# Position network inside TensorE's waits, row constants by TensorE, masked values on GpSimd, second softmax's tail by quarters

## The chip, the cores and the metric

The kernel runs on one Trainium2 chip, on 8 cores at once. Each core has five engines that work side by side: TensorE (PE, matrix products; its weight loads are shown as PEld), VectorE (DVE), ScalarE (ACT), GpSimd (POOL) and SyncE (SP, which here only issues transfers). Every core takes 4 of the 32 sequences, 128 tokens of width 128. There is no exchange between cores. The time of a run is the device time of the slowest core, in microseconds (us).

## The reference

```python
x = x + attn(cond_moe(x, cond_64))      # softmax over the 16 heads, head width 8
x = x + ffn(cond2(x, mask, cond_64))
# cond_moe: 8 experts, 2 kept by a router; h = leaky(x@w_gate) * (x@w_up); y = h@w_down,
#           plus one shared expert
# cond2: attention, 16 query heads of 64, one key/value head, one null key:
#   q, k = l2norm(q)*q_scale, l2norm(k)*k_scale;  sim = 8 q k^T + bias + causal + mask
#   bias from a small network over relative positions:
#     h = silu(ln(pos@w0 + b0, g0)); h = silu(ln(h@w1 + b1, g1)); bias = h@w2 + b2
#   out = ln(softmax(sim) @ v @ Wout, g_out)
# ffn: 2 loops, each: zn = rmsnorm(z)*norm_w; top 2 of 8 experts by softmax(zn@router);
#   z = z + sum_e w_e * (silu(zn@w1_e) * (zn@w3_e)) @ w2_e
```

## The kernel before

All programs are written out by hand: each engine has its own list of instructions, and semaphores (s for results, d for transfers) are the only order between engines. An instruction that waits holds back everything behind it on its engine. All 128 tokens of a core lie in the 128 partitions or along the free axis, so there is no loop over tiles; the only loops are over 8 experts, over halves (of heads or keys) and over the 2 loops of the expert network.

Order of the work on TensorE: filler products (`warm(n, bank)`, line 282: n products of 128x512 bf16 whose result nobody reads; their counts stand in the table WARM, line 53); the router's logits; the gates products (295); the router's weights spread over partitions (`expert_weights`, 306); ups (315); downs (323), whose end is the semaphore yT_mm. Then line 327, the first layer of the position network from the rows `rel_rows`; queries, keys and values of the first attention (335, 336, 340); its scores (349, sb_mm). Behind the scores stand w1 and wproj centred together (355, 357), Wout centred (362), the second layer of the position network (369 to 375), fillers, the transposes of the probabilities b_prob (403), the values' product (414), the projection (421, 422), the last layer of the position network (427, 430, 442), the second attention's keys and queries (432, 437), norms (396), the transposed keys (446, kdT), the bias products (384, 64 pieces), scores (454), fillers (pT_c), values (464) in two halves of heads with fillers (pT_c2) between, and the output product (473). Then two expert loops: three products per expert (503 high part, 506 with w_lo, 509 with nT_lo), transposes of the hidden rows (522, 531) and down products (538).

VectorE starts with the routing (820 to 845), then centres the three position rows (874 to 879), multiplies hidden rows (885, 892), makes the masked keys kj (896) and values v_b (924), the softmax over heads (905 to 920), and `rel_pre` and `rel_silu` for the position network. The second softmax runs in halves (965 to 1002: scale, bias, maximum, subtract, sum, reciprocal, normalise, transpose). `split_lo(e)` (814) makes the low part of expert e's weights after ScalarE's `split_hi(e)`; split 0 and 1 are made early, 2 to 6 around the second softmax's end, 7 in loop 0 (1075). ScalarE copies products out of PSUM and does exponentials, squares and tanh. GpSimd does powers (`half_rstd`, norms), the first half's normalisation (787) and small sums. SyncE issues all transfers at the start, among them rows (200 KB), a table of row constants already repeated for 128 partitions.

Of the kernel before, what the change touches and what calls it, by code (L numbers as in the profile page):

```python
# [22 lines left out]
P = 128  # L23
SEQ = 32
# [18 lines left out]
HEAD_HALVES = slice(0, CH // 2), slice(CH // 2, CH)  # L43
NEG = -1.0e30
# [8 lines left out]
WARM = {"start": 6, "gates": 3, "ups": 1, "yT": 1, "kj": 1, "b_prob": 2, "oT_b": 1, "xgT": 1, "pT_c": 17, "pT_c2": 7, "z0": 1}  # L53


def offsets(parts):
    at, out = 0, {}
    for name, width in parts:
# [8 lines left out]
    ("b_proj", 1), ("g_norm", 1), ("norm_w", 1), ("g_out", 1), ("q_scale", 1), ("k_scale", 1), ("null_k", 1), ("null_v", 1),  # L67
    ("power", CH // 2)])
REL_AT, REL_W = offsets([("rows", D), ("gains", D), ("b2", CH), ("at_pos", P), ("at_b", P)])
ROW_AT, ROW_W = offsets([("g1", D), ("b_proj_row", D), ("null_k_row", CD),  # L70
                         ("null_v_row", CD), ("null_bias", CH)])
# [4 lines left out]
def constants():  # L76
# [13 lines left out]
    c["power"] = np.full((P, CH // 2), -0.5)  # L90
# [3 lines left out]
def layer_kernel(nc, early, rel_in, gates, ups, downs, qkv, main, rows, x, key_mask, att, w_q, w_outT, w13, w2, out):  # L94
    with ExitStack() as ctx:
# [43 lines left out]
        def att_at(name):  # L139
            return att_sb[:, ATT_AT[name][0]:ATT_AT[name][1]]  # L140

        center, powers = main_at("center"), main_at("power")
# [6 lines left out]
        rel_a, rel_b, rel_c = (sb(f"rel_{n}", [P, D]) for n in "abc")  # L149
# [8 lines left out]
        scrap = sb("scrap", [P, CD])  # L158
        kTb = sb("kTb", [P, NB, 2 * KEYS])
        both_c = sb("both_c", [P, 2, D])  # L160
        w1_c, wproj_c = both_c[:, 0, :], both_c[:, 1, :]
# [13 lines left out]
        kj = sb("kj", [P, NB, AJ, SEQ])  # L175
        v_b = sb("v_b", [P, NB, AG, AJ, AD])
# [33 lines left out]
        names = ("early gates ups main rel_in rows downs x mask qkv att wq woutT w2 out").split()  # L210
# [6 lines left out]
            "rel_sum rel_rows rel_mm rel_copy rel_ss rel_half rel_pre rel_tanh rel_silu rel_bd bias_mm bias key_bias "  # L217

            "null_ss kTb_zero kTb_null k_gain both_mm both_c wc_mm wout_c xT_b x_b w13_hi w13_lo "
# [26 lines left out]
        def values_c(n):  # L246

            c, t = slice(n // 2 * 4, n // 2 * 4 + 4), slice(n % 2 * 2 * SEQ, (n % 2 + 1) * 2 * SEQ)
            return (oT[:, c, t].rearrange("p c (b q) -> p b c q", b=2),
                    ps[:, 4 + n % 2 * 2:6 + n % 2 * 2, 0:P].rearrange("p b (c q) -> p b c q", c=4))  # L250
# [27 lines left out]
        def _(pe):  # L278
# [219 lines left out]
            def w13_high(l, e, between=None):  # L498
                if l == 0:
                    pe.wait_ge(s["w13_lo"], e + 1)  # L500
# [650 lines left out]
```

## Time and profile before

| | us |
|---|---|
| runs: median, lowest, highest | 68.24, 68.18, 69.63 |
| the profiled execution | 68.34 |
| its slowest core (1): from first to last instruction | 66.6 |
| other cores | 63.4 to 66.4 |
| busy on core 1: PE, DVE, ACT, POOL | 60.5, 41.8, 32.0, 14.1 |
| mean granted TensorE clock of core 1 | 1.000 |

The profile shows one execution, on the slowest core unless another is named. Busy times are sums of an engine's instructions. The busy time of PE holds 12.9 us of fillers, 41 of them. The chain of waits is followed back from the last instruction, at each step to what released it. A duration of a product is modelled to its end in the pipeline, so rows of one line overlap. PEclk is the granted clock of TensorE as a share of 2.4 GHz.

### The profile page before, as it was taken

What the parts mean: (1) busy time and instruction counts of PE and PEld (TensorE: products, weight loads), DVE (VectorE), ACT (ScalarE), POOL (GpSimd) and SP (SyncE); (2) the same over time, 40 slices, a digit from 0 to 9 for tenths busy, and PEclk for the clock granted to TensorE, in tenths of its full rate; (3) what the DMA queues carried; (4) which work ended last, traced back from release to release, by engine and by line L of the source; (5) the groups of instructions that cost most, each with busy time, mean ns of one, the idle gap of its engine ahead of it and who ended that gap; (6) DMA issues with size and microseconds to landing.
All of it is one profiled execution on the core that took longest, in us unless ns stands there. A gap on an engine that the chain in (4) does not pass through costs nothing.

```text
span 66.6 us, 1695 instructions; the slowest of 8 cores (63.4 to 66.6 us)
## 1 busy us (share of the span) xinstructions
PE 60.5 (91%) x659; PEld 46.7 (70%) x659; DVE 41.8 (63%) x132; ACT 32.0 (48%) x84; POOL 14.1 (21%) x34
## 2 busy tenths in 40 slices
PE   5992899999999999999969989999999799999950
PEld 1440868986786779895424768786999688889940
DVE  0048002443799771599989798799972079999210
ACT  5220140005478735892539632978632538694300
POOL 4000000002653813459680004300000040000000
PEclk9999999999999999999999999999999999999999
DMA  0879999899999761000000000000000000000001
GB/s 0 101 172 231 270 328 282 305 368 290 253 339 241 248 248 44 0 5 10 0 0 0 10 0 0 5 0 0 0 0 0 0 10 0 0 0 0 0 0 39
DMA packets 3181, 6.33 MB, mean 95 GB/s; under 512 B 483, under 2 KB 1379, under 8 KB 3046
## 3 DMA queue, kind: packets, MB, share of 16 engines
q1 hardware_dynamic: 3174, 6.23, 32.4%
q8 instruction: 5, 0.08, 0.5%
q14 instruction: 2, 0.02, 0.1%
HBM read 6.17 MB, written 0.07 MB: 94 GB/s over the span
## 4 chain that ended last, share of the span: by engine, by line
PE 58%; DVE 21%; DMA 8%; issue 4%; ACT 3%; SPq 1%; DVEq 0%
PE ps L538 11%; DMA gates_sb<-in_gates 8%; PE ps L503 5%; PE ps L282 5%; PE ps L295 4%; PE ps L522 3%; PE ps L506 3%; PE ps L509 3%; PE ps L473 3%; PE ps L315 3%; PE ps L306 3%; PE ps L437 2%; PE ps L323 2%; DVE b_sum L915 2%; DVE c_prob L981 2%
## 5 line engine op out<-in xcount | busy, mean ns | idle before, releaser
L282 PE MATMUL ps<-const-bfloat16-1.0 128*128 128x512 bf16 x41 | 12.9, 442 | 0.8 <-PEq L1144 0.8
L702 ACT ACTIVATE tanh_f<-ps,st_half_t 128x256 f32<-128x256 f32 x16 | 7.1, 471 | 1.9 <-PE ps L509 1.7
L282 PEld LDWEIGHTS ps<-const-bfloat16-1.0 128*128 128x128 bf16 x41 | 4.1, 107 | 5.2 <-issue 2.7
L503 PE MATMUL ps<-w_hi,nT_hi 128*128 128x512 f32 x16 | 6.7, 421 | 0.8 <-ACT nT_hi L609 0.7
L1063 DVE SCALAR_TENSOR_TENSOR h_f<-ps,rt_w,a_f 128x256 f32<-128x256 f32 x16 | 7.0, 480 | 0.0
L506 PE MATMUL ps<-w_lo,nT_hi 128*128 128x512 f32 x16 | 6.4, 402 | 0.0
L1058 DVE SCALAR_TENSOR_TENSOR a_f<-tanh_f,ps 128x256 f32<-128x256 f32 x16 | 6.0, 415 | 0.0
L509 PE MATMUL ps<-w_hi,nT_lo 128*128 128x512 f32 x16 | 5.9, 391 | 0.0
L609 ACT ACTIVATE hT_f<-ps 128x512 f32<-128x512 f32 (+1 forms) x8 | 4.4, 545 | 2.9 <-PE ps L522 1.9
L814 DVE TENSOR_TENSOR w_lo<-w_sb,w_hi 128x512 fp32r<-128x512 f32 x8 | 5.2, 681 | 0.5 <-ACT w_hi L609 0.5
L609 ACT ACTIVATE w_hi<-w_sb 128x512 fp32r<-128x512 f32 x8 | 4.8, 621 | 0.0
L796 POOL TENSOR_TENSOR st_half_t<-st_ms,main_sb 128x1 f32<-128x1 f32 x2 | 1.1, 563 | 16.8 <-DVE st_ms L1046 11.2
L503 PEld LDWEIGHTS ps<-w_hi,nT_hi 128*128 128x128 f32 x16 | 3.0, 188 | 2.0 <-ACT nT_hi L609 1.3
L750 POOL TENSOR_SCALAR rel_stat<-rel_stat 128x1 f32<-128x1 f32 x2 | 0.7, 332 | 16.3 <-ACT rel_b L627 14.6
L538 PE MATMUL ps<-hT_f,w_sb 128*128 128x128 f32 x32 | 4.1, 275 | 0.0
L538 PE MATMUL ps<-w_sb,hT_f 128*128 128x128 f32 x32 | 4.1, 275 | 0.0
L295 PEld LDWEIGHTS ps<-early_sb,gates_sb 128*128 128x128 f32 x10 | 2.2, 328 | 2.3 <-DMA gates_sb<-in_gates 2.3
L538 PEld LDWEIGHTS ps<-hT_f,w_sb 128*128 128x128 f32 x32 | 3.8, 192 | 0.0
L538 PEld LDWEIGHTS ps<-w_sb,hT_f 128*128 128x128 f32 x32 | 3.8, 192 | 0.0
L295 PE MATMUL ps<-early_sb,gates_sb 128*128 128x128 f32 x10 | 2.5, 437 | 1.4 <-DMA gates_sb<-in_gates 1.4
L781 POOL TENSOR_TENSOR rq<-mq,main_sb 128x8 f32<-128x8 f32 x2 | 3.3, 1650 | 1.9 <-DVE mq L952 1.9
L885 DVE TENSOR_TENSOR h_a<-h_a,ps 128x256 f32<-128x256 f32 x2 | 0.8, 420 | 4.5 <-PE ps L306 4.5
(205 smaller groups left out, 122.3 us busy)
## 6 DMA issues: line engine op xcount, KB each, us to landing
w_sb<-in_w SPq DMA_DIRECT2D x8, 256.0 KB, 10.1
w_sb<-in_w SPq DMA_DIRECT2D x1, 1024.0 KB, 13.3
woutT_sb<-in_w_outT SPq DMA_DIRECT2D x1, 512.0 KB, 8.6
wq_sb<-in_w_q SPq DMA_DIRECT2D x1, 512.0 KB, 8.5
gates_sb<-in_gates SPq DMA_DIRECT2D x1, 320.0 KB, 5.1
ups_sb<-in_ups SPq DMA_DIRECT2D x1, 320.0 KB, 6.4
downs_sb<-in_downs SPq DMA_DIRECT2D x1, 320.0 KB, 6.7
rows_sb<-in_rows SPq DMA_DIRECT2D x1, 200.0 KB, 8.6
```

What stands on the lines that cost most here:

```text
L282: pe.matmul(ps[:, bank, :], ones[:, 0:P], ones, start=True, stop=True)
L295: mm = pe.matmul(ps[:, 4 + u // 2, u % 2 * P:(u % 2 + 1) * P], gates_sb[:, u * P:(u + 1) * P], xT, start=True, stop=True)
L503: pe.matmul(ps[:, GU_BANKS[e], :], nT_hi[:], w13_hi[:, e, :], start=True, stop=False)
L506: pe.matmul(ps[:, GU_BANKS[e], :], nT_hi[:], w13_lo[:, e, :], start=False, stop=False)
L509: pe.matmul(ps[:, GU_BANKS[e], :], nT_lo[:], w13_hi[:, e, :], start=False, stop=True).then_inc(s["gu_mm"], 1)
L538: mm = pe.matmul(ps[:, 0, 0:P], *parts, start=False, stop=(e == E - 1 and f == FC - 1))
L609: return act.activation(o, i, ACT.Copy, **k)
L702: act.activation(tanh_f[:, e, :], ps[:, GU_BANKS[e], 0:F], ACT.Tanh, scale=st[l]["half_t"][:]).then_inc(s["tanh_f"], 1)
L781: pool.tensor_tensor(rq[:, v], mq[:, v], powers, ALU.pow).then_inc(s["rq"], 1)
L814: dve.tensor_tensor(w13_lo[:, e, :], w13_sb[:, e, :], w13_hi[:, e, :].bitcast(F32), ALU.subtract).then_inc(s["w13_lo"], 1)
L1058: dve.scalar_tensor_tensor(a_f[:, e, :], tanh_f[:, e, :], 1.0, ps[:, GU_BANKS[e], 0:F], ALU.add, ALU.mult).then_inc(s["a_f"], 1)
L1063: dve.scalar_tensor_tensor(h_f[:, e, :], ps[:, GU_BANKS[e], F:], r["w"][:, e:e + 1], a_f[:, e, :], ALU.mult, ALU.mult).then_inc(s["h_f"], 1)
```

## The change

Position network. The three position rows are centred on VectorE ahead of the routing. Their first product moves from behind the downs to ahead of the gates (bank 7). `rel_pre` moves from VectorE to ScalarE (`rel_scaled`: a copy scaled by half, and tanh of the product itself). The transpose of the first layer stands between ups and downs. w1 is centred on its own behind the downs, once plain and once multiplied by g1, so that the second layer's product yields both forms (256 wide); it stands right behind the scores of the first attention. The third layer stands around the values' product. The bias products are issued in two halves, ahead of the key product and behind the first four queries.

Row constants. The rows transfer goes. The constants come as one row in rel_in, and TensorE spreads them over partitions: g1 and null_k ahead of the gates, the others behind Wout's centring into bank 2, copied by ScalarE (semaphore rows); TensorE waits for that copy and then runs the b_prob fillers in bank 2.

Masked values. ScalarE copies the values to SBUF (v_s), GpSimd multiplies by the mask. The exponents -0.5 are a GpSimd memset. w_lo of experts 6 and 7 is made by GpSimd in loop 0, those of 1 to 3 by VectorE behind the second attention, 4 and 5 within loop 0's routing.

Softmaxes. b_prob is normalised in two halves. The second half of heads of the second softmax is normalised and transposed by quarters, its values and output products follow by quarters, and the first half of the output product stands ahead of the second half's values. Both halves of kTb are written by VectorE.

Fillers: 6, 3, 5, 1, 11, 2, 1 for start, gates, b_prob, oT_b, pT_c, pT_c2, z0; the ones for ups, yT, kj and xgT go.

The core of the diff:

```diff
-WARM = {"start": 6, "gates": 3, "ups": 1, "yT": 1, "kj": 1, "b_prob": 2, "oT_b": 1, "xgT": 1, "pT_c": 17, "pT_c2": 7, "z0": 1}
+WARM = {"start": 6, "gates": 3, "b_prob": 5, "oT_b": 1, "pT_c": 11, "pT_c2": 2, "z0": 1}
-            sp.dma_start(rows_sb[:], rows).then_inc(d["rows"], 16)
...
-            warm(WARM["gates"], 7)
+            pe.wait_ge(d["rel_in"], 16)
+            pe.wait_ge(s["rel_rows"], 2)
+            pe.matmul(ps[:, 7, 0:2 * D], rel_at("at_pos"), rel_rows[:].rearrange("p a n -> p (a n)"), start=True,
+                      stop=True).then_inc(s["rel_mm"], 1)
+            pe.matmul(ps[:, 1, 0:ROWS_FIRST], rel_at("at_b"), rel_at("spread")[:, 0:ROWS_FIRST], start=True,
+                      stop=True).then_inc(s["g1_mm"], 1)
+            warm(WARM["gates"], 2)
...
+            pe.wait_ge(s["rel_silu"], 1)
+            pe.transpose(ps[:, 7, 2 * D:3 * D], rel_c[:], ident[:]).then_inc(s["rel_mm"], 1)
...
+            pe.matmul(ps[:, 6, 0:D], main_at("rel_w1T"), center, start=True, stop=True).then_inc(s["w1_mm"], 1)
...
+            pe.matmul(ps[:, 1, 0:2 * D], rel_at("at_b"), rel_rows[:].rearrange("p a n -> p (a n)"), start=True, stop=False)
+            pe.matmul(ps[:, 1, 0:2 * D], rel_a[:], w1_c[:].rearrange("p a n -> p (a n)"), start=False, stop=True
+                      ).then_inc(s["rel_mm"], 1)
...
+            pe.wait_ge(s["wproj_c"], 1)
+            centre_wout(4, 8).then_inc(s["wc_mm"], 1)
+            pe.wait_ge(s["v_s"], 1)
+            pe.matmul(ps[:, 2, 0:ROW_W - ROWS_FIRST], rel_at("at_b"), rel_at("spread")[:, ROWS_FIRST:], start=True,
+                      stop=True).then_inc(s["rows_mm"], 1)
+            pe.wait_ge(s["rows"], 1)
+            warm(WARM["b_prob"], 2)
...
+            pe.wait_ge(s["rel_silu"], 2)
+            pe.transpose(ps[:, 6, 0:P], rel_c[:], ident[:]).then_inc(s["rel_mm"], 1)
+            pe.matmul(ps[:, 1, 2 * D:2 * D + CH], rel_at("at_b"), rel_at("b2"), start=True, stop=False)
             pe.wait_ge(s["pT_b"], 2)
...
+            pe.wait_ge(s["rel_bd"], 1)
+            bias_mm(0, BIAS_FIRST)
             pe.wait_ge(s["xgT"], 1)
...
             queries(0, 4).then_inc(s["qc_mm"], 1)
+            bias_mm(BIAS_FIRST, SEQ // NB).then_inc(s["bias_mm"], 1)
...
+            values(0, 4)
             warm(WARM["pT_c2"], 2)
             pe.wait_ge(s["oT"], 2)
+            out_mm(0, 4)
+            for i in range(2):
+                pe.wait_ge(s["pT_c"], 2 + i)
+                if i:
+                    pe.wait_ge(s["oT"], 4)
+                values(4 + 2 * i, 6 + 2 * i)
+            pe.wait_ge(s["oT"], 4)
+            out_mm(4, 6)
+            pe.wait_ge(s["oT"], 6)
+            out_mm(6, 8).then_inc(s["out_mm"], 1)
...
+            copy(v_s[:], ps[:, 2, 0:P]).then_inc(s["v_s"], 1)
+            act.wait_ge(s["rel_mm"], 3)
+            act.activation(scrap_d[:], ps[:, 1, 0:D], ACT.Square, accum_out=rel_stat[:, 3:4]).then_inc(s["rel_ss"], 1)
+            act.wait_ge(s["wproj_mm"], 1)
+            copy(wproj_c[:], ps[:, 3, 0:D]).then_inc(s["wproj_c"], 1)
...
             copy(wout_c[:, 0:4, :].rearrange("p c n -> p (c n)"), ps[:, 0, :]).then_inc(s["wout_c"], 1)
+            rel_scaled(1, ps[:, 1, D:2 * D])
...
             copy(wout_c[:, 4:8, :].rearrange("p c n -> p (c n)"), ps[:, 3, :]).then_inc(s["wout_c"], 1)
+            act.wait_ge(s["rows_mm"], 1)
+            copy(rows_sb[:, ROWS_FIRST:], ps[:, 2, 0:ROW_W - ROWS_FIRST]).then_inc(s["rows"], 1)
...
+            pool.tensor_tensor(v_b[:].rearrange("p b g j d -> p (b g) j d"),
...
+            half_rstd(1)
...
+                    for e in (6, 7):
+                        pool.wait_ge(s["w13_hi"], e + 1)
+                        pool.tensor_tensor(w13_lo[:, e, :], w13_sb[:, e, :], w13_hi[:, e, :].bitcast(F32),
+                                           ALU.subtract).then_inc(s["w13_lo_pool"], 1)
...
+            for i, v in enumerate(HEAD_QUARTERS):
+                dve.tensor_tensor(c_prob[:, v], c_prob[:, v], c_inv[:, v].unsqueeze(2).broadcast_to([P, CH // 4, KEYS]),
+                                  ALU.mult).then_inc(s["c_norm_high"], 1)
+                dve.wait_ge(s["c_norm_high"], i + 1)
+                turn(v)
+            for n in (3, 5):
+                dve.wait_ge(s["oc_mm"], n + 1)
+                dve.tensor_scalar(*values_c(n), main_at("null_v"), None, ALU.add).then_inc(s["oT"], 1)
+            for e in range(1, 4):
                 split_lo(e)
...
                     dve.tensor_scalar(o_var[:], ps[:, 1, 0:1], 1.0 / D, LN_EPS, ALU.mult, ALU.add).then_inc(s["o_var"], 1)
+                    split_lo(4)
...
                 route_top(1 + l, 1e-9)
+                if l == 0:
+                    split_lo(5)
-                    if l == 0 and e == 2:
-                        split_lo(7)
```

## Rows read from the trace of the kernel before

**Rows 1.** View of the cores: span and mean granted clock of core 5.

```profile
core 5: 63.9 us, clock 1.000
```

**Rows 2.** Chain of waits, core 1, start to scores: start us, duration us, what.

```profile
1.66 5.13 DMA gates_sb<-in_gates
...
9.34 0.43 PE ps L282
9.76 1.91 PE ps L306 x16
11.67 1.94 PE ps L315 x10
13.61 1.29 PE ps L323 x10
14.90 0.62 PE ps L327 x2
...
17.01 0.59 PE ps L349 x32
```

**Rows 3.** The same chain, core 1, from the attention's transposes to loop 0.

```profile
21.47 0.67 PE ps L403 x4
...
23.52 0.49 PE ps L421 x2
...
24.99 0.22 PE ps L432 x2
...
34.36 0.36 DVE pT_c L1002
...
35.34 1.64 PE ps L282 x7
...
39.40 0.38 ACT nT_hi L609
...
45.29 0.61 DVE w_lo L814
```

**Rows 4.** Chain of waits, core 7, the gates and weight products.

```profile
6.12 2.50 PE ps L295 x10
...
9.06 1.26 PE ps L306 x16
```

**Rows 5.** View of the DMA issues: operation, count, KB, us to landing.

```profile
early_sb<-in_early SPq DMA_DIRECT2D x1, 106.0 KB, 2.1
```

**Rows 6.** Timeline, core 1, VectorE: first and last of three rel_rows operations; start, duration.

```profile
5.90 0.27 DVE L874 TENSOR_REDUCE rel_sum<-rel_in_sb 3x1 f32<-3x128 f32 x1
...
6.52 0.28 DVE L879 TENSOR_TENSOR rel_rows<-rel_rows,rel_in_sb 3x128 f32<-3x128 f32 x1
```

**Rows 7.** Timeline, core 1: ScalarE in the first softmax; the bias products.

```profile
18.75 0.75 ACT L639 ACTIVATE b_prob<-b_prob 128x256 f32<-128x256 f32 x2 [0.25 <-DVE b_prob L909]
...
19.86 0.59 ACT L609 ACTIVATE wout_c<-ps 128x512 f32<-128x512 f32 x1
...
20.54 0.28 ACT L645 ACTIVATE rel_a<-ps 128x128 f32<-128x128 f32 x1
...
27.86 1.10 PE L384 MATMUL ps<-rel_bd,main_sb 128*32 128x64 f32 x64
```

**Rows 8.** Timeline, core 1: second softmax, VectorE with and without GpSimd at work.

```profile
31.32 0.43 DVE L981 TENSOR_TENSOR c_prob<-c_prob,c_max 128x264 f32<-128x264 f32 x1
...
33.44 0.63 POOL L787 TENSOR_TENSOR c_prob<-c_prob,c_inv 128x264 f32<-128x264 f32 x1 [0.77 <-DVE c_inv L991]
...
33.75 0.61 DVE L981 TENSOR_TENSOR c_prob<-c_prob,c_max 128x264 f32<-128x264 f32 x1
```

**Rows 9.** Timeline, core 1: the copies of the first oT halves.

```profile
35.37 0.84 ACT L686 ACTIVATE oT<-ps,main_sb 128x256 f32<-128x256 f32 x2
```

**Rows 10.** Windows, core 2: us, busy of five engines, PEclk, DMA share, GB/s.

```profile
4.80:6.50 1.70, 0.00 (x0) 0.00 (x1) 1.49 (x9) 0.10 (x2) 0.00 (x0) 1.00 0.82 233
6.50:8.55 2.05, 2.05 (x11) 1.78 (x11) 0.30 (x2) 0.77 (x2) 0.00 (x0) 0.63 0.95 258
```

More of the change, by code:

```diff
@@ L89, in constants, with layer_kernel @@
     c["pair_of"] = p[:, None] // CD == np.arange(2)
-    c["power"] = np.full((P, CH // 2), -0.5)
     return {k: v.astype(np.float32) for k, v in c.items()}
-def layer_kernel(nc, early, rel_in, gates, ups, downs, qkv, main, rows, x, key_mask, att, w_q, w_outT, w13, w2, out):
+def layer_kernel(nc, early, rel_in, gates, ups, downs, qkv, main, x, key_mask, att, w_q, w_outT, w13, w2, out):
     with ExitStack() as ctx:
@@ L207, in layer_kernel @@
         result = sb("result", [P, D])
-        names = ("early gates ups main rel_in rows downs x mask qkv att wq woutT w2 out").split()
+        names = ("early gates ups main rel_in downs x mask qkv att wq woutT w2 out").split()
         d = {n: sem(f"d_{n}") for n in names}
@@ L456, in scores, with values @@
                 mm.then_inc(s["sc_mm"], 1)
-            def values(i):
-                pe.wait_ge(s["pT_c"], i + 1)
+            def values(first, last):
                 for b in range(NB):
@@ L468, in values, with out_mm @@
                         mm.then_inc(s["oc_mm"], 1)
-            def out_mm(i):
-                pe.wait_ge(s["oT"], 2 * i + 2)
-                for hp in range(4 * i, 4 * i + 4):
+            def out_mm(first, last):
+                for hp in range(first, last):
                     mm = pe.matmul(ps[:, 0, 0:P], wout_c[:, hp, :], oT[:, hp, :], start=(hp == 0), stop=(hp == HP - 1))
@@ L613, in split_hi, with rel_scaled @@
                 copy(w13_hi[:, e, :], w13_sb[:, e, :]).then_inc(s["w13_hi"], 1)
+            def rel_scaled(n, product):
+                act.wait_ge(s["rel_half"], n + 1)
+                half = rel_stat[:, 3 * n + 2:3 * n + 3]
+                copy(rel_b[:], product, scale=half).then_inc(s["rel_pre"], 1)
+                act.activation(rel_t[:], product, ACT.Tanh, scale=half).then_inc(s["rel_tanh"], 1)
             act.preload_act_table_set(EXP_SET)
@@ L683, in _ @@
             split_hi(5)
-            for n in range(3):
+            for n in (0, 1, 2, 4):
                 act.wait_ge(s["oc_mm"], n + 1)
@@ L688, in _ @@
                     split_hi(6)
[L689 removed]
+            split_hi(7)
             def hidden_copy(l, j):
@@ L1023, in _ @@
             less_greatest(1)
-            turn(0)
+            dve.wait_ge(s["c_norm"], 1)
+            turn(HEAD_HALVES[0])
             total(1)
@@ L1142 @@
                          "wg": arr("L0_cond_wg").T, "tie": const["tie"]})})
-    order = ["early", "rel_in", "gates", "ups", "downs", "qkv", "main", "rows", "x", "key_mask", "att", "w_q", "w_outT", "w13", "w2"]
+    order = ["early", "rel_in", "gates", "ups", "downs", "qkv", "main", "x", "key_mask", "att", "w_q", "w_outT", "w13", "w2"]
     nc = _bacc.Bacc("TRN2", target_bir_lowering=False, num_devices=CORES)
```

227 lines of the change are left out of this document (95 added, 132 removed).

## Prediction

> **What bounds the kernel now.** I read the spans of the cores first. All eight run the same program on different tokens, yet core 1, the slowest, needs 66.6 us and core 5 63.9 [rows 1]; the slowest makes the time. The chain of waits of core 1 then says where a microsecond counts. It starts with the transfer of gates, which lands at 6.79 [rows 2]. From there TensorE is busy nearly without a gap up to the scores of the first attention, whose last product ends at 17.60; then VectorE's softmax, TensorE, VectorE again and TensorE take turns [rows 2, 3]. So a filler product on TensorE in the first part is time, and later each hand-over is.
>
> The products of the first part run at two speeds, although the view of cores prints a mean granted clock of 1.000 for core 5 [rows 1] and for core 1 too. The ten pieces of the gates product take 2.50 us on core 7 [rows 4]; the ten of the ups product, the same size, take 1.94 on core 1, partly fast [rows 2]. The down products take 1.29 for ten [rows 2]. That is the 1.2 GHz level and then the 2.4 GHz one. On core 7 TensorE worked unbroken from 6.12 and rose inside the weight products (1.26 us instead of core 1's 1.91), at about 9.6: 3.5 us later. Core 1 worked unbroken from 6.83 and rose inside the ups products, at about 12.9: 6.1 us later. These two are the ends of what is seen. Fully fast, I put the gates at 1.35, weight products at 1.02 and ups at 1.31 (from the down products' pace).
>
> **To the first layer's output (yT_mm, 14.90 before).** The centring of the position rows goes to VectorE's head. The rel_in transfer is issued behind early's, which needs 2.1 us [rows 5]; it lies between about 3.2 and 5.9, where the reduction ran without waiting for it [rows 6]. I take 3.4, next to early's. Three VectorE operations span 0.90 (5.90 to 6.80) [rows 6]: 4.3. The routing behind them is 0.3 later, and its weights at about 6.3 are needed only near 9.8, so that costs nothing unless gates come 3 us sooner. TensorE now does, ahead of gates, the 256-wide position product (0.62 fast [rows 2], about 1.0 slow), a 192-wide one (0.7) and three fillers (0.43 each when slow [rows 2], 1.3): it reaches gates at 7.35 instead of 6.83, 0.5 late. The slow filler behind the gates goes. But TensorE is now unbroken from 4.35. With core 1's 6.1 us it rises at 10.45; I take 10.6. Then gates end at 9.85, the weight products at 11.2, ups at 12.5, a transpose (0.13) and downs (1.29) at 13.95: a gain of 0.95. Bounds: the rise comes 3.5 us after 4.35 (yT_mm at 12.7, gain 2.2), or the early three-row products do not count and it comes 6.1 us after 7.35 (15.25, loss 0.35). rel_silu(0) and the two ScalarE passes ahead of it end at about 12.2, before the downs need VectorE's results.
>
> **To the scores (sb_mm, 17.60).** Behind yT_mm stood the position product 0.62 and two fillers of 0.32 [rows 2]; in their place stands w1's centring (0.22), hidden behind the copy of yT. The queries and keys start at +0.4 instead of +0.95, and kj (0.69) now sets the end, with ScalarE's w1_c copy done 0.4 earlier. 2.70 becomes 2.13: gain 0.55, bounds 0.4 and 0.7.
>
> **To the projection (line 421, 5.92 behind the scores).** Here I expect the loss. Call the end of the scores S.
> ScalarE: the exponentials began at S+1.15 and took 0.75 [rows 7]. Now two 256-wide pairs (1.05) run first on TensorE, ScalarE squares their result (0.28 and the read of the sum 0.1), then copies wproj (0.28): free at S+1.7, exponentials done at S+2.45. Then, in program order, wout 0.59 [rows 7], rel_pre and tanh 0.6, wout 0.59, and the copy of the row constants, 0.36: S+4.6. If nothing delays the exponentials it is S+4.05.
> TensorE waits for exactly this copy (rows) and, behind it, runs five fillers into the same bank: seven took 1.64 [rows 3], so five take about 1.2. Only then, at S+5.8, come the transposes of b_prob, which before began at S+3.87 [rows 3] and whose first half would be ready at S+4.1. The two halves of b_prob therefore buy nothing.
> From the transposes to line 421 it was 2.05 (21.47 to 23.52) [rows 3]; now the rel transpose, b2 and rel_w2 products lie in between (about 0.25 net): 2.3. Line 421 comes at S+8.1 instead of S+5.92: loss 2.2. Bounds: 1.4 (S+4.05, fillers 1.0) and 2.6 (ScalarE 0.3 later).
> v_b on GpSimd: nearest rows are its 264-wide product of 0.63 [rows 8] and smaller ones; 512 elements cost 1.0 to 2.4. It starts at S-0.5, and half_rstd(1) behind it is needed only at S+3.1, after ScalarE's first wout: hidden. Without that cover a microsecond of it would count. The rows transfer of 200 KB that goes away was long landed on this core: nothing.
>
> **To the second softmax.** Line 421 to the key products was 1.47 (23.52 to 24.99) [rows 3]; rel products, a filler and a transpose go, half of the bias products (64 pieces in 1.1 [rows 7], so 0.5) comes: 1.22, gain 0.25. From the key products to the end of the first turn was 9.73 (24.99 to 34.72) [rows 3]. The second half of the bias products delays kdT by 0.35, kTb on VectorE alone costs 0.3, but the bias is off the path and split_lo(1) too: gain 0.1 (0 to 0.25).
>
> **The tail by quarters.** Before, seven fillers (35.34 to 36.98) outlasted the turn, so the second values came 0.4 late, and all sixteen pieces of the output product followed (from the turn to 39.38: 4.66) [rows 3]. Now the first half of the output product waits only for oT, two ScalarE copies in 0.84 from 35.37 [rows 9]: it runs from +1.53 to +2.43. Then values 0.3, copies 0.38, values 0.3, two output quarters 0.9: +4.31. Gain 0.35, bounds 0.2 and 0.5.
>
> **First expert loop.** VectorE had one split in the path (45.29, 0.61) [rows 3]. Now splits 1 to 3 stand behind the last quarter's values and end 0.25 after the sum of squares is there; split 4 (0.62) delays the routing, split 5 (0.62) the weights, split 7 leaves: 0.25 + 0.62 + 0.62 - 0.61 = 0.88 more before the second pair of h_f, for which TensorE waited already. I take 0.8, bounds 0.3 and 1.2. GpSimd's splits (1.0 to 1.3 each) start at about 3.0 behind out_mm and are needed at 5.7 and 7.2.
> A GpSimd operation beside VectorE costs: the second c_prob subtraction took 0.61 while GpSimd's product ran, the first 0.43 [rows 8]. The Trainium skill (SBUF — State Buffer, SBUF: two separate sides) says that the two engines share a port pair as an exclusive lock, held for a whole instruction, when VectorE reads two SBUF inputs; this trace agrees in kind. By that rule a whole GpSimd split can stand before a VectorE operation (rival D).
>
> **Sum.** -0.95 - 0.55 + 2.2 - 0.25 - 0.1 - 0.35 + 0.8 = +0.8 us on the profiled execution's 68.34 (66.6 span and 1.74 around it): 69.1. The median of the runs is 68.24, 0.1 lower, within my rounding.
>
> **Rivals.**
> A, the other side: the clock rises early on every core. Price: yT_mm at 12.7, 1.25 less than forecast, so 67.9; it beats the kernel before once the slowest core rises by about 8.9. For: work is unbroken from 4.35, and core 7 needed 3.5 us. Against: eight cores must all be quick, and core 1 took 6.1.
> B, the clock falls in the thinner tail. Eleven fillers instead of seventeen end at about 1.6 us before the first turn, and another 0.4 is idle before the output product. Core 2 shows the price: after 1.70 us without a product the granted clock was 0.63 in the next 2.05 us [rows 10]. Some 3 us at half speed on TensorE, half of it on the path, cost 1.5: 70.6. Against: a core that was early has time to lose. The Trainium skill (TensorE: Matmul & The Clock Gate, What's actually happening) says that the throttled state is the default and activity releases it, which speaks for A early and for B here; core 2 agrees.
> D, the two engines hold each other up in loop 0. Price from the rows: 0.18 on a VectorE operation that meets GpSimd [rows 8], and some five operations meet the two splits: 0.9 on the path, 70.0. Against: most of VectorE's operations there read PSUM, and GpSimd has 1 us to spare before its results are needed.
> C, the stall on rows is not there, because ScalarE's copies overlap more than I think or the wait ends early: only 1.0 is lost, and the parts cancel at about 68.
>
> **How the numbers follow.** Forecast 0.45 (own range 68.3 to 70.0), A 0.15, B 0.15, C 0.17, D 0.08. Two per cent, about what can be told from no change, is 66.9 and 69.6. Faster takes the low end of A and C: 0.1. Slower takes B, most of D and a fifth of the forecast: 0.3. Within: 0.6. The sum of all good bounds is near 66 and of all bad ones near 71.3; 67.4 to 70.7 leaves out 1 in 10 on each side at most.
>
> **What would show it.** In the trace after: TensorE unbroken from about 4.4 and down products done near 14 (first term); TensorE idle for about a microsecond before five fillers, waiting for ScalarE's copy of the rows, with b_prob long done (second); output products in three groups ending 4.3 behind the first turn; splits 4 and 5 on the chain in loop 0. I am wrong if b_prob's transposes begin as soon as b_prob is there, if the slowest core rises before 9, or if a granted clock below 1 stands in the tail.

## The result and the profile after

The changed kernel takes 72.16 us (median of 4 runs, 72.12 to 72.27) against 68.21 for the kernel before beside it: a ratio of 1.066, 95% interval 1.053 to 1.080. It is slower, by 3 us more than the 69.1 forecast. The medians here are over all executions of a kernel and the ratios over those near its fastest alone, so a ratio can lie above or below what the two medians give. All time that the two profiled executions differ by lies in the spans: 70.4 and 66.6 us of core 1, 1.7 around both.

The view of the cores of after, which answers to [rows 1], already tells a part of it. In before only core 2 had a mean granted clock under 1; here seven of eight cores stand at 0.976 or less, and core 2 alone keeps the full clock from 11.2 us up to the expert loops' end.

```profile
core 0: 70.3 us, clock 0.927
core 1: 70.4 us, clock 0.927
core 2: 69.4 us, clock 0.998
core 3: 70.3 us, clock 0.976
core 4: 70.1 us, clock 0.976
core 5: 70.1 us, clock 0.976
core 6: 70.4 us, clock 0.927
core 7: 67.7 us, clock 0.975
```

The chain of waits of core 1 after (start us, duration us, what) answers to [rows 2, 3]:

```profile
1.22 1.84 DMA rel_in_sb<-in_rel_in
...
4.14 1.19 PE ps L299 x2
...
7.36 1.96 PE ps L306 x10
9.32 1.02 PE ps L316 x16
10.34 1.31 PE ps L325 x10
...
19.26 0.24 ACT rows_sb L621
19.55 1.26 PE ps L287 x5
20.81 0.44 PE ps L408 x4
...
35.72 1.57 PE ps L478 x8
37.29 0.56 PE ps L470 x16
37.87 0.36 DVE oT L1055
38.37 0.52 PE ps L470 x16
38.89 2.01 PE ps L478 x8
...
55.75 0.38 ACT nT_hi L621
```

The gates product is partly fast and the weight products take 1.02 instead of 1.91: the clock rose before 9.3. Further down TensorE waits for ScalarE's copy of the row constants (19.26) and puts five fillers (19.55) ahead of b_prob's transposes. In the tail eight pieces of the output product take 2.01, where sixteen took 2.05 before: half clock.

From the timelines of each core I took where every stage starts. Core 1, us, the last row from the start of nT_hi of loop 1 to the result; "core 2 after" is a core whose clock did not fall in tail or loop 0:

| stage | core 1 before | core 1 after | core 2 after |
|---|---|---|---|
| start to copy of yT | 14.94 | 13.08 | 14.03 |
| to b_max (end of the scores) | 2.68 | 2.35 | 2.35 |
| to b_prob's transposes | 3.85 | 5.22 | 5.23 |
| to the projection | 2.05 | 2.29 | 2.28 |
| to the key and value product | 1.30 | 1.22 | 1.24 |
| to the first values | 10.04 | 10.17 | 10.16 |
| tail, first values to nT_hi | 4.54 | 6.60 | 5.14 |
| loop 0 | 12.70 | 14.82 | 14.45 |
| loop 1 | 12.22 | 12.32 | 12.30 |

On core 1 the differences are -1.86, -0.33, +1.37, +0.24, -0.08, +0.13, +2.06, +2.12 and +0.10, together +3.75, which is the whole loss. All before the first values sums to -0.53; tail and loop 0 cost 4.2. Every core of before has a tail of 4.5 and a loop 0 of 12.7. After, tails are 5.14 on five cores and 6.6 to 6.8 on cores 0, 1 and 6; loop 0 is 14.4 to 14.9 on cores 0, 1, 2 and 6, and 16.0 on the four others.

The column of core 2 shows how much of the loss needs no fall of the clock. Against core 1 of before it starts 0.9 earlier and still ends 2.8 later (69.4 and 66.6 us), of which the tail makes 0.60 and loop 0 1.75. The falls cost core 1 another 1.46 and 0.37 there (6.60 against 5.14, 14.82 against 14.45); it had started 0.95 before core 2, so the slowest span is 1.0 over core 2's.

**The clock.** Windows of core 1 after (us, busy time of five engines, PEclk, DMA share, GB/s):

```profile
32.50:34.20 1.70, 0.01 (x1) 0.00 (x0) 1.64 (x5) 0.34 (x2) 1.29 (x4) 1.00 0.00 0
34.20:35.70 1.50, 1.02 (x18) 0.38 (x18) 1.32 (x6) 1.47 (x5) 0.31 (x2) 1.00 0.00 0
35.70:37.30 1.60, 1.58 (x16) 1.35 (x20) 0.49 (x2) 0.49 (x1) 0.00 (x0) 0.69 0.00 0
37.30:45.00 7.70, 7.04 (x52) 5.38 (x53) 4.76 (x16) 3.04 (x10) 2.25 (x4) 0.50 0.01 3
45.00:46.60 1.60, 1.60 (x6) 1.31 (x5) 1.50 (x5) 0.65 (x2) 1.60 (x2) 0.51 0.00 0
46.60:48.00 1.40, 1.40 (x8) 1.13 (x7) 1.40 (x5) 0.95 (x2) 0.00 (x0) 1.00 0.00 0
```

The eleven fillers end at 32.5, TensorE stands idle for 1.8 us, and while it works on the output product the clock goes to 1.2 GHz. It stays there until 46.6, through 7.04 us of work in 7.70. On cores 3, 4, 5 and 7 the fall comes in loop 0 instead, after TensorE waited 1.16 us for VectorE (windows of core 4, same columns):

```profile
44.50:46.30 1.80, 0.88 (x3) 0.48 (x3) 1.80 (x5) 0.53 (x2) 0.31 (x1) 1.00 0.00 0
46.30:48.30 2.00, 1.62 (x6) 1.19 (x6) 2.00 (x6) 0.49 (x2) 0.00 (x0) 0.65 0.00 0
```

A wait of TensorE alone does not decide it. All eight cores stand idle for 1.8 us ahead of the first values and only three fall there; cores 2, 3, 4, 5 and 7 all wait 1.16 us in loop 0 and core 2 does not fall. The three that fell in the tail had come to full clock at 8.5 to 9.0 us, the others at 3.5 or at 9.4 to 11.2; in e15 below it was the five at 8.8 to 9.2. What picks the core is not shown.

**Loop 0.** The timeline of core 2 after (start, duration, engine, line, operation), where no fall blurs it:

```profile
43.16 2.55 POOL L834 TENSOR_TENSOR w_lo<-w_sb,w_hi 128x512 fp32r<-128x512 f32 x2
...
43.81 0.69 DVE L871 SCALAR_TENSOR_TENSOR rt_kept<-rt_rank,rt_exp 128x8 f32<-128x8 f32 x1 [0.24 <-ACT rt_exp L739]
...
44.99 1.27 DVE L848 TENSOR_TENSOR w_lo<-w_sb,w_hi 128x512 fp32r<-128x512 f32 x1
46.18 0.28 DVE L881 TENSOR_SCALAR rt_w<-rt_kept,rt_inv,st_half_t 128x8 f32<-128x8 f32 x1
```

rt_kept, a row of eight elements, took 0.17 before; here it takes 0.69, and the split behind it 1.27 where such a split takes 0.6 [rows 3]. rt_kept ends 0.07 behind GpSimd's first split (43.16 and half of 2.55 is 44.43). Split 5 ends at 46.26, which is 0.55 behind GpSimd's second one (45.71), as if its own 0.6 began there. Operations between them that read one SBUF array kept their length: rt_inv, the reciprocal at 44.79, took 0.16.

### The profile page after: what moved, and what is told of

It is laid out like the page before. It is cut to its first block, busy times and chain, and to the rows that moved or that the text cites. A ratio compares the mean times of both kernels' runs of the same rounds, so it can differ in the third digit from the quotient of the medians.

```text
span 70.4 us, 1724 instructions; the slowest of 8 cores (67.7 to 70.4 us)
## 1 busy us (share of the span) xinstructions
PE 62.5 (89%) x667; PEld 49.2 (70%) x667; DVE 41.8 (59%) x133; ACT 33.5 (48%) x90; POOL 17.8 (25%) x38
## 4 chain that ended last, share of the span: by engine, by line
PE 74%; DVE 10%; ACT 6%; issue 3%; DMA 3%; SPq 1%; DVEq 0%
PE ps L550 10%; PE ps L515 7%; PE ps L518 7%; PE ps L521 6%; PE ps L478 5%; PE ps L287 5%; PE ps L534 4%; PE ps L306 3%; DMA rel_in_sb<-in_rel_in 3%; PE ps L470 2%; PE ps L445 2%; PE ps L325 2%; PE ps L335 2%; PE ps L299 2%; PE ps L389 2%
## 5 line engine op out<-in xcount | busy, mean ns | idle before, releaser
L287 PE MATMUL ps<-const-bfloat16-1.0 128*128 128x512 bf16 x29 | 9.6, 466 | 1.3 <-PEq L1163 0.8
L515 PE MATMUL ps<-w_hi,nT_hi 128*128 128x512 f32 x16 | 7.7, 480 | 0.5 <-ACT nT_hi L621 0.5
L518 PE MATMUL ps<-w_lo,nT_hi 128*128 128x512 f32 x16 | 7.3, 454 | 0.0
L287 PEld LDWEIGHTS ps<-const-bfloat16-1.0 128*128 128x128 bf16 x29 | 3.0, 114 | 5.0 <-issue 2.8
L826 POOL TENSOR_TENSOR st_half_t<-st_ms,powers 128x1 f32<-128x1 f32 x2 | 1.1, 562 | 18.5 <-DVE st_ms L1066 10.5
L521 PEld LDWEIGHTS ps<-w_hi,nT_lo 128*128 128x128 f32 x16 | 3.4, 214 | 0.9
L478 PE MATMUL ps<-oT,wout_c 128*128 128x128 f32 x16 | 3.6, 398 | 0.4 <-ACT oT L708 0.4
L518 PEld LDWEIGHTS ps<-w_lo,nT_hi 128*128 128x128 f32 x16 | 3.5, 220 | 0.6
L810 POOL TENSOR_TENSOR rq<-mq,powers 128x8 f32<-128x8 f32 x2 | 3.3, 1652 | 1.9 <-DVE mq L972 1.9
L478 PEld LDWEIGHTS ps<-oT,wout_c 128*128 128x128 f32 x16 | 3.1, 283 | 1.0 <-ACT oT L708 0.9
## 6 DMA issues: line engine op xcount, KB each, us to landing
wq_sb<-in_w_q SPq DMA_DIRECT2D x1, 512.0 KB, 10.6
```

Of the source, the lines that this page charges most:

```text
L287: pe.matmul(ps[:, bank, :], ones[:, 0:P], ones, start=True, stop=True)
L478: mm = pe.matmul(ps[:, 0, 0:P], wout_c[:, hp, :], oT[:, hp, :], start=(hp == 0), stop=(hp == HP - 1))
L515: pe.matmul(ps[:, GU_BANKS[e], :], nT_hi[:], w13_hi[:, e, :], start=True, stop=False)
L518: pe.matmul(ps[:, GU_BANKS[e], :], nT_hi[:], w13_lo[:, e, :], start=False, stop=False)
L521: pe.matmul(ps[:, GU_BANKS[e], :], nT_lo[:], w13_hi[:, e, :], start=False, stop=True).then_inc(s["gu_mm"], 1)
L810: pool.tensor_tensor(rq[:, v], mq[:, v], powers[:], ALU.pow).then_inc(s["rq"], 1)
```

## The experiments

Fifteen kernels ran, each beside the kernel before, whose median was between 67.8 and 68.4. Theory T1: the tail's thinner fillers let the clock fall. T2: the w_lo splits in the routing and on GpSimd carry loop 0. T3: the row constants stall the front. T4: the quarters cost by themselves. The rival to all is that the loss lies in something they share, the new front, or that transfers carry it.

**e1: the tail's fillers alone, in the kernel before.**

```diff
-"pT_c": 17, "pT_c2": 7
+"pT_c": 11, "pT_c2": 2
```

> The kernel before with only the tail's fillers of the changed one: pT_c 17 to 11, pT_c2 7 to 2. Nothing else differs. Theory 1 (the clock): the pause of TensorE before the first values of the second attention grows from 0.5 to about 1.9 us, a second pause follows behind the two fillers, the granted clock goes to 0.5 in the tail on some cores, and the time is 1.5 to 3.5 us above the kernel before (70 to 71.5). Rival: fewer fillers alone are harmless, since the second values start 0.4 earlier: 67.8, clock 1.0 throughout; the fall then needs the changed kernel's order.

70.02 us (69.31 to 70.98), ratio 1.033 (1.025 to 1.041). Three cores keep a tail of 4.3 to 4.4; five have 5.95 to 6.4. Core 4, windows:

```profile
30.00:34.00 4.00, 1.73 (x22) 0.48 (x19) 3.76 (x12) 2.30 (x6) 1.96 (x6) 1.00 0.00 0
34.00:36.00 2.00, 1.68 (x20) 1.38 (x21) 1.51 (x4) 1.39 (x3) 0.00 (x0) 0.62 0.00 0
36.00:38.00 2.00, 2.00 (x12) 2.00 (x12) 2.00 (x4) 0.00 (x0) 0.00 (x0) 0.52 0.03 8
```

So this edit alone, which takes work away from TensorE, costs 1.6 us by the medians and some 2.2 by the ratio (0.033 of 67). The fillers stand on no path while the clock is up: without a fall the thinner tail is even 0.1 shorter.

**e2: the fillers put back, in the kernel after.**

```diff
-"pT_c": 11, "pT_c2": 2
+"pT_c": 18, "pT_c2": 3
```

> The changed kernel with pT_c 11 to 18 and pT_c2 2 to 3 fillers. Theory 1: no core falls before the expert loops; the tail from the first values to nT_hi is 5.1 us on all cores instead of 6.6 on the falling ones. But the pauses inside loop 0 stay, so the clock falls there on some cores (loop 0 16.0 us instead of 14.8): time 71 to 72, hardly better. Rival (a fall anywhere is the tail's doing): with the tail filled no core falls at all, loop 0 is 14.5 and the time about 70.7.

72.31 us (71.32 to 73.42), ratio 1.070 (1.036 to 1.105). In the profiled run, 71.32 us, no core fell in the tail, which took 5.14 on all, and loop 0 took 14.45 on seven cores and 16.06 on one. The median did not move, though: the execution time is that of the slowest of eight cores, and in the other executions one or more cores still had a clock of 0.976. In which stage those fell is not shown: in the profiled run the two cores at 0.975 fell in loop 0 (core 0) and behind a pause of 1.78 us in the second attention's scores (core 5). T1 holds for the tail, but loop 0 has a fall of its own. The slowest core of the profiled run (69.6 us) never fell behind the front, so about 3 us of the loss are there without a fall.

**e3: the w_lo splits all on VectorE and out of the routing, in the kernel after.**

```diff
...
-                    for e in (6, 7):
-                        pool.tensor_tensor(w13_lo[:, e, :], ...
-                    split_lo(4)     # in the routing
-                    split_lo(5)
+            split_lo(1)             # ahead of the last two groups of values
-            for e in range(1, 4):
+            for e in range(2, 7):   # and 7 in the loop, as before
```

> The changed kernel with the low parts of the expert weights back on VectorE, in the places of the kernel before (1 ahead of the last values, 2 to 6 behind them, 7 in loop 0). Theory: the pair of VectorE splits inside the routing and GpSimd's two beside them cost 1.75 us in loop 0 without any fall (14.45 against 12.70 on the core that kept its clock) and cause the falls that come in loop 0. Loop 0 is then 12.7 to 13 where the clock stays up; cores that fall in the tail stay near 14. Time 69.5 to 71. Rival: loop 0 is long because of the clock alone; then it stays above 14 on all cores and the time above 71.5.

71.94 us (71.81 to 72.17), ratio 1.071 (1.064 to 1.078). Loop 0 is 13.73 instead of 14.45 on cores without a fall, and none falls inside loop 0. But four cores fell in the tail (6.6 to 6.8), and they set the time. The places are not those of before, as the expectation says: before had four splits behind the last values (3 to 6), this has five (2 to 6). On core 3 they run from 38.66 to 41.75 and hold up the sum of squares, `st_ms`, until 41.66. That is where 13.73 against the 12.70 of before comes from, and the placing gained 0.7, not the 1.75.

**e4: the splits alone, in the kernel before.** The splits placed as in the kernel after (1 to 3 behind the values, 4 and 5 in the routing, 6 and 7 on GpSimd).

> The kernel before with only the placing of the splits changed as in the changed kernel (1 to 3 behind the last values, 4 and 5 inside the routing of loop 0, 6 and 7 on GpSimd). Theory: loop 0 is 14.5 us instead of 12.7 where the clock stays up, and 16.0 where TensorE's waits in it bring the clock down: time 70 to 71.6. VectorE's rt_kept takes 0.67 instead of 0.17 and split 5 takes 1.27 instead of 0.65 beside GpSimd. Rival (my sum on record: 0.8 for the placing alone): 69.1.

70.09 us (69.77 to 70.50), ratio 1.044 (1.034 to 1.055). Tail 4.53, loop 0 14.45, and 16.05 on two cores whose clock fell there: the same two numbers as after. The whole price of loop 0 is in this edit. I had not expected what cores 1 and 5 did: TensorE paused 2.68 and 2.48 us within the second attention's scores, and the clock fell behind it on both.

**e5: the wait for the row constants moved, in the kernel after.**

```diff
-            pe.wait_ge(s["rows"], 1)
-            warm(WARM["b_prob"], 2)
+            pe.wait_ge(s["b_sub"], 2)
+            warm(WARM["b_prob"], 6)
...
+            pe.wait_ge(s["rows"], 1)
             pe.wait_ge(s["pT_b"], 2)
```

> The kernel after, with TensorE's wait for the row constants moved from ahead of the five fillers in front of b_prob's transposes to just ahead of the values' product, and the five fillers put into bank 6 instead of bank 2. If the row constants stall the front (my theory), b_prob's transposes come about 0.95 us earlier on every core (b_max to transposes 4.3 instead of 5.22, no later than 0.1 behind b_prob), and the whole is 71.2. If something else sets that stage (the rival: the longer product list, or VectorE's halves of b_prob), it stays at 5.2 and the whole at 72.1. If the gain is given back later by a longer wait ahead of the tail's fillers, the transposes come earlier but the first values do not.

73.94 us (73.91 to 74.02), before 68.13. Transposes come 4.66 behind b_max on all cores, 0.56 sooner and not 0.95. TensorE's own list (core 7, timeline) is what remains:

```profile
17.78 1.95 PE L371 MATMUL ps<-main_sb,woutT_sb 128*128 128x128 f32 x16
19.66 0.61 PE L379 MATMUL ps<-rel_in_sb 3*128 3x208 f32 x2
20.20 1.27 PE L287 MATMUL ps<-const-bfloat16-1.0 128*128 128x512 bf16 x5
21.31 0.60 PE L408 MATMUL ps<-ident,b_prob 128*128 128x128 f32 x4
```

b_prob was ready at 20.9, its first half earlier; the transposes start behind the fillers, at 21.3. That the whole came out 1.8 us slower was against every expectation. On core 7 the clock fell at 35.6 and stayed down until 49.3: tail 7.12, loop 0 15.50. In each of its four executions at least one core had a mean clock of 0.905, which after never showed (lowest 0.924).

**e6: the tail by quarters alone, in the kernel before.**

```diff
-            normalise()
-            turn(1)
+            for i, v in enumerate(HEAD_QUARTERS):
+                dve.tensor_tensor(c_prob[:, v], ...); turn(v)
-            values(1); out_mm(0); out_mm(1)
+            out_mm(0, 4); values(4, 6); values(6, 8); out_mm(4, 6); out_mm(6, 8)
```

The second group of fillers goes from 7 to 3 with it.

> The kernel before, with only the tail by quarters put in (values, normalising, turns and the output product as after; fillers 17 and, ahead of the second wait, 3; VectorE's third w_lo split stands ahead of the last two groups of values as before). First values to nT_hi was 4.53 before and 5.14 after on cores whose clock did not fall. If the quarters themselves cost (theory), this is 5.1 here too, loop 0 stays at 12.7 and the whole is 68.9. If the 0.6 comes from what surrounds the tail after (the rival), it is 4.2 to 4.5 here, as I forecast, and the whole is 67.9 to 68.3.

69.32 us (68.16 to 70.10), before 68.13. The tail takes 5.14 on all eight cores, as after without a fall. Loop 0 takes 13.13 instead of 12.70, which I had not forecast: splits 3 to 6 stand behind the last values, which now come later. T4 holds: quarters cost 0.6 in the tail and, with four splits behind them, 0.4 in loop 0. The kernel after has three there and pays nothing for them: `st_ms` starts 1.07 behind nT_hi on its core 2, as on core 1 of before.

**e7: the new front alone** (after with the tail of before, 17 and 7 fillers, and the splits placed as in before, where split 1 stands behind kd).

> The kernel after with the tail of before (halves, 17 and 7 fillers) and the w_lo splits all on VectorE and placed where they don't lie in the routing: only the new front is left of the change. By the sum of the stages: the first layer ends earlier by about 0.9 on the slowest core, the stage from b_max to the projection takes 7.5 instead of 5.9, tail 4.53, loop 0 12.7: about 68.6, the same as before within 0.5. If the front were the cause of the loss, it would be at 70 or more.

69.16 us (68.89 to 69.26), before 68.13. Tail 4.54 and loop 0 12.70 to the hundredth. The front is not the main cause of the loss, but it brings nothing either: 1.0 slower, half a microsecond more than its stages gave me.

**e8: the same with the wait moved as in e5.**

> The same front with TensorE's wait for the row constants moved behind the transposes as in e5_after_rows. If the stages add up: 0.95 less than e7_after_front, 67.6, a little faster than before (by 0.6 to 1.0). If an earlier front only brings a longer wait or a clock fall in the scores, it stays at 68.2 or more.

68.66 us (67.70 to 68.95): half of e7's loss goes, as the stage says (4.66 for 5.22). Cores 0 and 5, early ones, paused 1.41 and 1.96 us in the scores.

**e9: only splits 6 and 7 on GpSimd, in the kernel before; e10: only splits 4 and 5 in the routing.**

```diff
 e9
+                    for e in (6, 7):
+                        pool.tensor_tensor(w13_lo[:, e, :], ...
...
-            for e in range(3, 7):
+            for e in range(3, 6):
-                    if l == 0 and e == 2: split_lo(7)
 e10
+                    split_lo(4)     # behind o_var
+                    split_lo(5)     # behind route_top
-            for e in range(3, 7):
+            for e in (3, 6):
```

> The kernel before, with only the w_lo splits 6 and 7 given to GpSimd in loop 0 (VectorE keeps 1 to 5 where before had them and loses two). Theory (the two engines hold each other up): two GpSimd splits together take about 2.5 us, VectorE operations of the routing beside them grow as after, and loop 0, 12.70 before, takes 13.5 to 14 although VectorE has one operation of 0.6 less in the loop. Rival (GpSimd works beside VectorE for nothing, the loss in loop 0 is only the two VectorE splits put into the routing): loop 0 takes 12.1 to 12.7, whole 67.6 to 68.2.

> The kernel before, with only VectorE's w_lo splits 4 and 5 moved into the routing of loop 0 as after (GpSimd has none; split 6 stands behind split 3, split 7 where it was). If the two moved splits carry the loss: loop 0 takes 13.7 to 14.0 (12.70 and 0.65 for each of the two), whole 69.3. If GpSimd carries it: the routing has slack and loop 0 takes 12.7 to 13.2.

e9: 68.33 us (67.59 to 71.39), ratio 1.014 (0.999 to 1.030), which by itself is open; the stage is not: loop 0 13.72 on seven cores and 13.78 on one, though VectorE has one split less there. Core 0, timeline:

```profile
38.97 2.54 POOL L806 TENSOR_TENSOR w_lo<-w_sb,w_hi 128x512 fp32r<-128x512 f32 x2
39.08 1.21 DVE L843 SCALAR_TENSOR_TENSOR rt_kept<-rt_rank,rt_exp 128x8 f32<-128x8 f32 x1 [0.24 <-ACT rt_exp L719]
...
40.78 0.76 DVE L853 TENSOR_SCALAR rt_w<-rt_kept,rt_inv,st_half_t 128x8 f32<-128x8 f32 x1
```

rt_kept starts 0.11 behind GpSimd's first split and ends at 40.29, when that split (38.97 and half of 2.54 is 40.24) has ended; rt_w ends at 41.54, the second split at 41.51. They take 1.21 and 0.76 instead of 0.17 and 0.29: 1.5 us more on the path, less the 0.6 of the split that left it, against 1.02 measured. This is the rule that I cited of the Trainium skill (SBUF — State Buffer, SBUF: two separate sides), a lock held for a whole instruction, and rt_kept, which reads two SBUF arrays, agrees with it in time; by it, up to 1.27 (one split here) for each operation that arrives wrongly.

e10: 68.30 us (67.81 to 69.14), ratio 1.020 (1.008 to 1.031). Loop 0 takes 13.85, 1.15 more: two splits of 0.65, less a little slack. Both halves cost about the same; together they give 1.75 (e4) and not 2.2. Split 4 in the routing puts rt_kept later against GpSimd's first split, so that it loses 0.5 there (0.69 after) and not 1.0.

**e11: w2 issued late, in the kernel before.** The pauses of TensorE in the scores needed a cause. The profile calls them "issue", a wait for nothing that it shows. Windows of core 6 in e6, whose pause began at 25.9:

```profile
25.00:26.00 1.00, 0.91 (x63) 0.77 (x52) 0.79 (x2) 1.00 (x3) 1.00 (x1) 1.00 0.27 113
26.00:27.00 1.00, 0.00 (x0) 0.00 (x0) 0.59 (x1) 1.00 (x3) 0.01 (x1) 1.00 0.28 106
27.00:28.00 1.00, 0.00 (x0) 0.00 (x0) 0.00 (x0) 0.14 (x1) 0.00 (x0) 1.00 0.07 16
```

and its DMA queues from 24 to 26 and, behind the dots, from 26 to 28 (packets, MB, share):

```profile
q1 hardware_dynamic: 86, 0.36, 44.0%
...
q1 hardware_dynamic: 15, 0.10, 13.1%
q8 instruction: 1, 0.02, 3.2%
q14 instruction: 1, 0.01, 1.1%
```

The second packet of the instruction queue q8 comes only as the weights drain, from 26.46 to 27.47, and TensorE goes on at 28.72, 1.25 behind its end. Core 0 of the same run had that packet from 24.84 to 25.83, reached the scores only at 27.09, and did not pause. The traces of all runs hold 41 such pauses, of 0.17 to 2.81 us, and each one ends 1.2 to 1.6 us behind the end of the last q8 packet before it, however long it was.

```diff
+            sp.wait_ge(s["sc_mm"], 2)
             sp.dma_start(w2_sb[:]...
```

> The kernel before, with one wait added: the sync engine issues the w2 transfer (1 MB, the last one) only when the second attention's scores are done. In several traces TensorE pauses 1.0 to 2.8 us after the eleventh or thirteenth piece of the scores, waiting for nothing that the profile shows, and each time the packet of the instruction queue that comes near it landed late, next to the end of the weight traffic. Theory (the fetch of TensorE's instructions stands behind the weights in the DMA engines): the weights end some 3 us sooner, the instruction packet too, no core pauses in the scores, and the whole is 0.3 to 1.0 less than before, 67.2 to 67.9. Rival (the pause has nothing to do with the transfers): pauses of the same size on the cores whose front was early, whole as before.

No pause is left but one of 0.18, on core 6, where the packet ended at 23.17 and the scores go on at 24.76, 1.59 behind it. The packet starts between 21.0 and 23.5 on every core. From the key product to the first values it is now 10.04 to 10.50 on all cores, where before's early cores needed up to 11.3 and e6's up to 14.06. Ten runs have a median of 67.04 us (66.61 to 68.25), before thirteen with 67.89 (66.63 to 68.91); the ratio is 1.001 (0.995 to 1.007). So the pauses go with the transfer, and the late instruction packet is what they follow; that the kernel is faster by 0.85 is not shown.

**e12: the front at its best** (e8, with ScalarE's exponentials ahead of the square and the projection's copy, two fillers for five, w2 late).

> e8_front_rows with three more edits: ScalarE's exponentials ahead of its square of the second hidden product and of the projection's copy, two fillers instead of five ahead of b_prob's transposes, and w2 issued late as in e11_before_w2late. Theory: b_max to transposes goes from 4.66 to 3.9 to 4.1 (3.85 before), and with no pause the whole is 67.2, about 1.0 faster than before. Rival: TensorE's longer list of products (rows product, 256-wide pairs) sets the stage; it stays at 4.5 or more, and the whole at 68.2.

68.24 us (67.52 to 68.89), ratio 1.018 (1.002 to 1.034). Transposes 4.42 behind b_max, 0.24 less; the outcome lies between the theory (3.9 to 4.1) and the rival (4.5 or more). On core 6 b_prob was whole at 19.73 and its transposes began at 20.31, behind the rows product (19.32 to 19.93) and the fillers: TensorE's list sets this stage there, and in it Wout's second half had waited 0.34 for ScalarE's copy of wproj. No version of the new front beat the kernel before.

**e13: e5 with the fillers of e2; e14: the same with the splits of e3.**

> e5_after_rows with eighteen and three fillers in the tail instead of eleven and two. If e5 lost its time to the clock: no fall in the tail, transposes 4.66 behind b_max, loop 0 at 14.45, or 16.05 on a core whose clock falls inside it, whole 71.3 to 71.9, about 2.3 under e5 and 0.5 under e2_after_fill (72.31). If the moved wait or the fillers' bank cost something themselves, it stays above 73.

> e13_after_rows_fill with the w_lo splits all on VectorE and out of the routing, as in e3_after_split: of the change only the front (with the wait moved) and the tail by quarters are left. If the parts add up: tail 5.14, loop 0 13.73 (as e3 on cores without a fall), whole 69.5, that is e8_front_rows (68.66) and 1.0. If something else of the change costs: 70.3 or more.

e13: 71.45 us (71.16 to 71.81), ratio 1.073 (1.062 to 1.085). No core falls in the tail (5.14 on all), and with that e5's 73.94 goes down by 2.5: e5 lost its time to the clock, not to the moved wait. Loop 0 is 14.4 to 14.5 on three cores and 16.05 on five. e14: 70.47 us (70.13 to 70.64), ratio 1.059 (1.052 to 1.066), 1.0 over the forecast. The stages are as forecast (tail 5.14, loop 0 13.73); what I missed is the start. Its slowest core copied yT at 14.79, at 12.9 to 13.4 six of the others; its position product started 0.6 later than on cores 2, 4 and 6 (4.63 against 4.0), and its weight products still took 1.98, at the low clock. The parts add up stage by stage, and the slowest core adds its own start.

**e15: w2 late, in the kernel after.**

> The kernel after with w2 issued when the second attention's scores are done, nothing else. Its profiled run showed no pause in the scores, and what it loses lies behind them: 71.9 to 72.3, the same as after. If transfers were behind the clock falls or the loss in loop 0 too (rival), it comes to 71 or less.

72.33 us (72.14 to 72.50), ratio 1.087 (1.080 to 1.095) to a before of 67.83 on that chip. The time stayed. Five cores fell in the tail. The w2 transfer has no part in the loss; no other was moved.

## Why the prediction was wrong, step by step

**First layer: mechanism right, size by luck.** I forecast -0.95 with a rise at 10.6, for core 1. Core 1 rose at 9.0 (-1.86, twice the forecast), and the slowest start was core 2's, 0.9 under before's slowest, with a rise at 11.2. That 0.9 and 0.95 agree is luck: it is another core with another rise. rel_in landed at 3.06, not 3.4. The position product itself took 1.19 and not 1.0 at the low clock. Rival A, an early rise on every core, did not come, but on core 7 the clock was up at 4.1 and yT was copied at 10.68.

**To the scores.** -0.33 for -0.55, just short of the lower bound of 0.4.

**Scores to projection: the stall was there, and smaller.** +2.2 forecast, +1.6 measured, inside 1.4 to 2.6. ScalarE's copy of the rows ended 0.4 sooner than the sum said, the five fillers delayed the transposes by 1.1. I had blamed the row constants for all of it. e5 gives them 0.56; e12 another 0.24 to ScalarE's order and the fillers; the 0.57 that stay I put down to TensorE's longer list, which no run took apart. Rival C, a loss of only 1.0, is out.

**Projection to first turn.** -0.35 forecast, +0.05 measured. Half of the bias products is in the way: kdT starts 2.91 behind the key product (24.16 to 27.07) where it was 2.34 (24.82 to 27.16), 0.57 and not the 0.35 of my sum. The bias going off the path gives nearly all of it back.

**The tail by quarters: this step failed, and it failed twice.** I had -0.35. Without any fall it is +0.6 (e6). Timeline of core 2 after:

```profile
36.68 1.16 PE L478 MATMUL ps<-oT,wout_c 128*128 128x128 f32 x8 [0.38 <-ACT oT L708]
36.86 0.31 DVE L1018 STREAM_TRANSPOSE pT_c<-c_prob 128x128 f32<-128x128 f32 x1
37.77 0.37 PE L470 MATMUL ps<-pT_c,v_c 32*64 32x64 f32 x16
38.18 0.37 ACT L708 ACTIVATE oT<-ps,main_sb 128x128 f32<-128x128 f32 x1 [1.03 <-PE ps L470]
...
38.77 0.37 PE L470 MATMUL ps<-pT_c,v_c 32*64 32x64 f32 x16 [0.63 <-DVE oT L1055]
39.07 1.31 PE L478 MATMUL ps<-oT,wout_c 128*128 128x128 f32 x8
```

The first quarter is turned by 36.65, but its values stand behind eight output pieces until 37.77; the second quarter's wait for the copies of the first; and nothing overlaps the copies of the last. In before the second values (at 36.91 on core 1) came ahead of all sixteen output pieces, whose first eight covered the copies. I had that order in my sum and set 0.9 for the first half of the output product, then 0.3, 0.38, 0.3 and 0.9, for what measures 1.09, 0.41, 0.59, 0.30 and 1.35: the hand-overs were priced as bare copies and products, without the time from the end of one to the start of the next. The other failure is the fillers. I gave rival B, the fall in the thinner tail, 0.15, "a core that was early has time to lose". But the time is that of the slowest of eight cores, and any of them can fall. In every execution of after at least two cores showed a mean clock of 0.924 to 0.927, and in the profiled one the 0.927 is that of the three that fell in the tail. B's price, 1.5, was right (1.46 on core 1, 5.14 to 6.60). It was the likely case, not the unlikely one, and with it came the sign that I had named, a granted clock below 1 in the tail.

**Loop 0: this step failed in its size.** +0.8 forecast, +1.75 measured without a fall. The term of 0.25 for splits 1 to 3 measured nothing. The two splits in the routing are the 1.15 of e10, near my 1.24. The rest is rival D, which I had left out of the sum: GpSimd held up rt_kept by 0.52 and split 5 by 0.6, and with split 7 gone (0.6) that makes 1.7 of the 1.75. I priced it at 0.18 an operation from [rows 8] with five operations. The row was a partial overlap; e9 shows a whole GpSimd split in front of an operation of eight elements. And a cost that I did not have: TensorE's longer waits in loop 0 let the clock fall there too, for another 1.6 (16.05 against 14.45) on half of the cores.

Of the 2.95 by which span and forecast differ on core 1, the tail makes 2.4, loop 0 1.3, the last loop 0.1, and the front takes 0.9 off. Without any fall, by core 2's 2.8 over before's span, the time would have been about 71.1 (an estimate), which is still above the range: the hand-overs of the tail and rival D were enough to make the forecast wrong, and the clock came on top.

## What to carry to other kernels

A filler product in a wait is not slack (e1 took eleven away and lost 1.6 us): before thinning them, ask what the clock does if TensorE idles there, and on eight cores count the chance that any one of them falls. Large GpSimd work beside a chain of small VectorE operations can cost a whole GpSimd instruction at each meeting, however small the operation (e9). Cutting a stage into quarters pays only if the overlap won is more than the added hand-overs, each priced from the end of one product to the start of the next (0.6 here) and not by the copy in between (0.37).

## What the runs showed of the hardware that I had not expected

TensorE can starve for its own instructions: 41 pauses of 0.17 to 2.81 us in the second attention's scores, each ending 1.2 to 1.6 us behind an instruction packet that came late beside weight transfers; holding one 1 MB transfer back left one, of 0.18 (e11), and none in e12 and e15. It also means that an early front was partly worth nothing in before.

The clock, once down, stayed down through dense work, on core 1 after from about 36.3 to 46.6. The Trainium skill (TensorE: Matmul & The Clock Gate, What's actually happening) says that the throttled state is the default and activity releases it. These windows agree in that the clock rose under work; but 7.04 us of work in 7.70 had gone by at half clock before it did. And from the first microseconds cores differ: with the same instructions the 256-wide position product took 1.19 on core 1 and 0.67 on core 7, because one was still at 1.2 GHz and the other at 2.4.
